# High and low products of a graph attention kernel in PSUM banks of their own

**Trace summary.** How to read it: one execution, slowest core, us unless ns; L and a number is a source line. 1 busy time by engine, 2 the same in 40 slices (tenths; PEclk the granted TensorE clock), 3 DMA queues, 4 the chain that set the end, 5 groups by cost and what they waited for, 6 DMA issues and landing times.

```text
span 996.4 us, 22165 instructions
## 1 busy us (share of the span) xinstructions
PE 977.3 (98%) x8587; PEld 868.7 (87%) x8587; DVE 734.8 (74%) x1367; ACT 87.0 (9%) x213; POOL 139.5 (14%) x262
## 2 busy tenths in 40 slices
PE   5999999999999999999999999999999999999997
PEld 4887888888888888888888888888888888888886
DVE  6998999977776678767776678767776678767511
ACT  5887600000000000000000000000000000000000
POOL 0310012111101111111111110111111110100000
PEclk9998999999999999999999999999999999999999
DMA  9999299998898888988898888888898888850000
GB/s 297 204 213 221 55 218 222 222 219 173 165 186 163 161 164 176 177 161 163 166 185 162 160 164 178 174 160 163 168 182 163 161 164 179 171 123 11 21 11 12
DMA packets 64486, 160.34 MB, mean 161 GB/s; under 512 B 6608, under 2 KB 31568, under 8 KB 64464
## 3 DMA queue, kind: packets, MB, share of 16 engines
q0 software_dynamic: 36864, 134.23, 70.4%
q1 hardware_dynamic: 26624, 24.91, 8.3%
q10 hardware_dynamic: 976, 0.92, 0.4%
HBM read 285.87 MB, written 8.39 MB: 295 GB/s over the span
## 4 chain that ended last, share of the span: by engine, by line
PE 97%; DVE 1%; ACT 1%; DMA 0%; issue 0%; ACTq 0%
PE acc L402 45%; PE acc L399 45%; PE acc L360 5%; PE turn_acc L352 1%; DMA g_mem<-x 0%; DVE stats L584 0%; ACT late L483 0%; ACT y_t L490 0%; DVE mean_var L587 0%; DVE late L632 0%; ACT g_mem L494 0%; DVE turned L647 0%; PE side_acc L388 0%; ACT std L478 0%; DVE late L789 0%
## 5 line engine op out<-in xcount | busy, mean ns | idle before, releaser
L402 PE MATMUL acc<-g_mem,turned 128*128 128x258 f16 x4096 | 896.2, 273 | 0.2 <-DVE g_mem L769 0.2
L399 PE MATMUL acc<-g_mem,turned 128*128 128x256 f16 x4096 | 896.0, 273 | 0.0
L402 PEld LDWEIGHTS acc<-g_mem,turned 128*128 128x128 fp8e4 x4096 | 401.3, 98 | 51.0 <-DVE g_mem L765 0.9
L399 PEld LDWEIGHTS acc<-g_mem,turned 128*128 128x128 fp8e4 x4096 | 401.3, 98 | 46.9
L687 DVE TENSOR_SCALAR mask<-raw 128x2048 fp8e4<-128x2048 bf16 x256 | 294.3, 1212 | 0.0
L692 DVE STREAM_TRANSPOSE turned<-mask 128x512 int32<-128x512 int32 x256 | 245.5, 1015 | 0.0
L247 POOL DMA_DIRECT2D raw<-adj x256 | 138.8, 543 | 736.9 <-DVE mask L687 665.5
L777 DVE COPY e_sums<-acc 128x2 f32<-128x2 f32 x64 | 10.1, 158 | 233.6 <-PE acc L402 233.5
L360 PE MATMUL acc<-w_ext,y_t 128*128 128x258 f32 x256 | 60.3, 389 | 0.9 <-ACT y_t L490 0.9
L360 PEld LDWEIGHTS acc<-w_ext,y_t 128*128 128x128 f32 x256 | 48.4, 194 | 8.0 <-issue 1.2
L789 DVE SCALAR_TENSOR_TENSOR late<-acc,rden,late 128x256 f32<-128x256 f32 x64 | 31.0, 484 | 3.5
(11 more groups left out here) (61 smaller groups left out, 99.2 us busy)
## 6 DMA issues: line engine op xcount, KB each, us to landing
raw<-adj POOLq DMA_DIRECT2D x256, 512.0 KB, 9.2
late<-x SPq DMA_DIRECT2D x64, 128.0 KB, 7.6
out<-late SPq DMA_DIRECT2D x64, 128.0 KB, 6.9
g_mem<-x SPq DMA_DIRECT2D x15, 512.0 KB, 9.2
g_mem<-x ACTq DMA_DIRECT2D x1, 256.0 KB, 4.0
g_mem<-x SPq DMA_DIRECT2D x1, 256.0 KB, 3.6
w_ext<-L_gnn_W_fc ACTq DMA_DIRECT2D x1, 256.0 KB, 6.0
wa_b<-L_gnn_w_att ACTq DMA_DIRECT2D x1, 256.0 KB, 7.1
```

Source lines behind the costliest of these rows:

```text
L399: return nc.tensor.matmul(acc[:, bank, 0:D], turned_t, low[:, t], start=False, stop=False)
L402: return nc.tensor.matmul(acc[:, bank, 0:D + 2], turned_t, high_e[:, t], start=(t == 0), stop=(t == NT - 1))
```

**Timings so far.**

- time, median of 3 runs: 997.61 us (997.32 to 998.98)
- time of the profiled execution: 998.11 us
- its span in the profile: 996.4 us
- TensorE products busy: 977.3 us, 98% of the span
- VectorE busy: 734.8 us, 74%
- ScalarE busy: 87.0 us, 9%
- TensorE's share of the chain that ended last: 97%
- mean granted TensorE clock: 0.996

**Task.**

```python
h = jnp.maximum(_layernorm(x, axis=-1), 0.0)
# _L0_gnn_ref(h, A, W_fc, b_fc, w_att, b_att):
H = h @ W_fc + b_fc
s_src = H @ w_att[:d]
s_dst = H @ w_att[d:]
scores = s_src[:, None] + s_dst[None, :] + b_att
scores = jnp.where(A > 0, scores, NEG_INF)
alpha = softmax(scores, axis=1)
x = x + alpha @ H
```

**Modification.** The low products get four banks of their own, `low_acc`; the four banks that two small tiles of the first stage held become views of them. In a row tile of the ring all 64 high products come first, then the 64 low ones. A new semaphore, `summed_high`, is raised after the last high product. The epilogue takes the denominators on it, adds the scaled high sums to the residual in a new eighth step, and waits for `summed` only in front of its last operation, which adds the scaled low sums. The first three row tiles, whose products come in pieces, keep high and low products in turn, into separate banks. TensorE waits for `g_mean_ready` (the mean row copied out of the bank that is reused) before row tile 3.

```diff
-EPI_STEPS = 7
+EPI_STEPS = 8
...
-        turn_acc = ctx.enter_context(nc.psum_tensor("turn_acc", [P, 2, 512], F32))
-        side_acc = ctx.enter_context(nc.psum_tensor("side_acc", [P, 2, 512], F32))
+        low_acc = ctx.enter_context(nc.psum_tensor("low_acc", [P, RING, 512], F32))
+        turn_acc, side_acc = low_acc[:, 0:2], low_acc[:, 2:4]
...
-                def low_product():
-                    return nc.tensor.matmul(acc[:, bank, 0:D], turned_t, low[:, t], start=False, stop=False)
...
-                if t == 0:
-                    high_product()
-                    return low_product()
-                low_product()
-                return high_product()
+            def low_product(bank, slot, t):
+                return nc.tensor.matmul(low_acc[:, bank, 0:D], turned_tile(slot, t), low[:, t], start=(t == 0), stop=(t == NT - 1))
+
+            def high_product(bank, slot, t):
+                return nc.tensor.matmul(acc[:, bank, 0:D + 2], turned_tile(slot, t), high_e[:, t], start=(t == 0), stop=(t == NT - 1))
...
                 def row_tile(i, bank, slot):
                     pe.wait_ge(transposed, F * (i + 1))
                     wait(pe, out_ready, i - RING + 1)
                     pe.nop(nofuse=True)
                     for t in range(NT):
-                        mm = products(bank, slot, t)
+                        mm = high_product(bank, slot, t)
+                    mm.then_inc(summed_high, 1)
+                    for t in range(NT):
+                        mm = low_product(bank, slot, t)
                     mm.then_inc(summed, 1)
 
+                pe.wait_ge(g_mean_ready, 1)
                 for i in range(FIRST_ROWS, RING):
...
-                dve.wait_ge(summed, i + 1)
+                dve.wait_ge(summed_high, i + 1)
                 nc.vector.tensor_copy(e_sums[:], acc[:, n, D:NE]).then_inc(epi_step, 1)
...
                 dve.wait_ge(epi_step, EPI_STEPS * i + 7)
+                nc.vector.scalar_tensor_tensor(base, acc[:, n, 0:D], rden[:, 0:1], base,
+                                               ALU.mult, ALU.add).then_inc(epi_step, 1)
+                dve.wait_ge(epi_step, EPI_STEPS * i + 8)
                 wait(dve, stored[n], 16 * w)
-                nc.vector.scalar_tensor_tensor(y_out[:, n], acc[:, n, 0:D], rden[:, 0:1], base,
+                dve.wait_ge(summed, i + 1)
+                nc.vector.scalar_tensor_tensor(y_out[:, n], low_acc[:, n, 0:D], rden[:, 0:1], base,
                                                ALU.mult, ALU.add).then_inc(out_ready, 1)
```

More of the change, by code:

```diff
@@ L214, in build @@
         transposed = sem("transposed")
+        summed_high = sem("summed_high")
         summed = sem("summed")
@@ L393, in _, with turned_tile @@
             mm.then_inc(g_mean_psum, 1)
-            def products(bank, slot, t):
-                turned_t = at[:, slot, t // PACK, :, t % PACK]
-                def low_product():
-                    return nc.tensor.matmul(acc[:, bank, 0:D], turned_t, low[:, t], start=False, stop=False)
-                def high_product():
-                    return nc.tensor.matmul(acc[:, bank, 0:D + 2], turned_t, high_e[:, t], start=(t == 0), stop=(t == NT - 1))
-                if t == 0:
-                    high_product()
-                    return low_product()
-                low_product()
-                return high_product()
+            def turned_tile(slot, t):
+                return at[:, slot, t // PACK, :, t % PACK]
+            def low_product(bank, slot, t):
+                return nc.tensor.matmul(low_acc[:, bank, 0:D], turned_tile(slot, t), low[:, t], start=(t == 0), stop=(t == NT - 1))
+            def high_product(bank, slot, t):
+                return nc.tensor.matmul(acc[:, bank, 0:D + 2], turned_tile(slot, t), high_e[:, t], start=(t == 0), stop=(t == NT - 1))
             def direct_products():
@@ L422, in direct_products @@
                         for t in range(begin, end):
-                            mm = products(row, row, t)
+                            mm_high = high_product(row, row, t)
+                            mm_low = low_product(row, row, t)
                         if end == NT:
-                            mm.then_inc(summed, 1)
+                            mm_high.then_inc(summed_high, 1)
+                            mm_low.then_inc(summed, 1)
                 def row_tile(i, bank, slot):
```

**After the run.** The changed kernel takes 994.72 us (median of 16 runs, 994.13 to 996.58), the kernel before 997.44 us (16 runs beside them, 996.67 to 998.98). The profiled execution took 995.35 us, its span is 993.6 us.

What follows compares the result with a forecast made beforehand. TensorE was taken to bound the stretch changed, at an unchanged pace, with the last row tile's epilogue alone setting the end: 997.61 - 1.34 = 996.27 us, predicted as 996.3 us, range 995.2 to 997.6 us.

Steps and rivals of the forecast that it cites:

- the products keep their pace in the new order and in banks of their own: TensorE's row tiles: 8,192 products at the old pace, since both products of a tile loaded weights before, at 98 ns.
- the added VectorE operation costs nothing: Row tile epilogues: about 0.48 us more per row tile, some 31 us in all, inside 233.6 us that VectorE waits anyway.
- the epilogue of the last row tile alone sets the gain: End of kernel: all VectorE operations but the final one run during the last low products; final one starts 1.34 us earlier.
- the last store follows it: End of kernel: the last store follows the final VectorE operation, so the end also comes 1.34 us earlier.
- The way to the other side: Row tile products: unbroken runs to one bank pace worse; 1 ns each costs 8.2 us, about 1004.5 us; chance of slower 0.10.

**Why the prediction was wrong.**

The kernel became 2.7 us faster (997.44 to 994.72 us, ratio 0.9977, 0.9970 to 0.9983), where 1.34 us were forecast. **The main cause is the last store, in two parts: it is issued 1.34 us sooner behind the last product, because the denominators are taken while low products run, and sooner by that much it no longer meets a transfer of instructions, so that it lands 1.7 us after its issue and not 3.2 us.**

- That the products keep their pace in the new order and in banks of their own was right: 1,828 products in the 200 us from 500 to 700 us, before and after, and loads of 98 ns. With the order and the banks kept but the denominators taken late, the count was the same, and the time was 996.84 us against 997.34 us, not told apart from the kernel before.
- That the added VectorE operation costs nothing was right: VectorE had 5.8 us more to do in those 200 us, and TensorE's idle time in front of its high products, all of it waiting for VectorE, stayed at 0.2 us.
- That the epilogue of the last row tile alone sets the gain, and that it is 1.34 us, was right as far as the issue of the last store: 1.85 us behind the first operation that waits for the last product before, 0.51 us now.
- **The step that failed was "the last store follows it", which took the time from the store's issue to the end as fixed.** It was 4.1 us before and 2.5 us after. In the kernel before, a 16 KB transfer on the DMA queue that the profile calls "instruction" runs from 993.0 to about 994.3 us. The packets of the last store start 0.1 us behind it, and a sixteenth of the store waits until the transfer is over and is through only at 995.1 us. In the changed kernel the store is through before that transfer starts, at 992.9 us. In the changed kernel with three VectorE operations that nothing needs put in front of the last one, 1.02 us long, the store met the transfer again (landing 3.8 us), and the time was 997.44 us, all of the gain gone. With seven, 2.35 us long, the store came behind the transfer (landing 1.7 us), and the time was 997.28 us: 1.33 us more of delay for nothing.
- The transfer belongs to TensorE's way out of the row tiles, a branch that took 3.7 to 3.8 us in the two kernels, with one such transfer in it and the next some 0.7 us behind it. With TensorE made to wait for its own last product before it took that branch, in the kernel before, both transfers came later, the store lay between them and landed in 1.7 us with the old epilogue; the time was 995.82 us beside 996.92 us. With the same wait in the changed kernel, the first transfer fell just ahead of the store, which then took 2.4 us, and the time was 995.67 us beside the same 996.92 us; TensorE's branch ended at 993.5 us there, 0.3 us behind the landing, so that not all of this loss is the store's. A wait behind the branch moved nothing: transfer and store met as before (3.4 us, 997.65 us).
- The way to the other side, a worse pace of products that go to one bank in unbroken runs, did not show; the count of products denies it.

What could have been seen ahead: the median landing of the stores on the page was 6.9 us, from the stretch in which adjacency loads fill the DMA engines. The last store had them almost to itself, and yet took 3.2 us, nearly twice the 1.7 us of the stores just before it, which were issued under the same quiet. The view of the six stores that the kernel before issued from 920 us on says so:

```profile
DMA to landing us min/median/max: 1.7/1.7/3.2
```

That difference was a price that a moved store could save.

The Trainium skill's page "Runtime: NRT & Kernel Launch", section "Instruction fetch mechanics", says that a sequencer refills its instructions in blocks of 16 KiB over a DMA queue of its own, fetches the next block while it runs the present one, and that a taken branch whose target lies outside the two blocks at hand can't go on until the target's block is fetched. The traces agree: 16 KB a transfer, one within the branch of 3.7 us, the next some 0.7 us behind it, even when TensorE stands waiting there. The section calls the cost of crossing a block mostly hidden. Here a transfer cost 1.5 us, as a delay of another engine's store, and the measurement decides.

That a single one of the 16 DMA engines was held is read from the amount that straggles, 8.4 KB, and from its time: in the three traces in which transfer and store start within 0.2 us of each other (the kernel before, the same with TensorE's wait behind the branch, and the changed kernel with three operations put in), the rest begins where the transfer ends, at 994.3, 995.4 and 994.0 us. No row shows the engine's number, so this step is argued and not shown. Nor was it tried to end the program without these transfers.

**What to carry to other kernels.**

At the end of a kernel, follow the last store past its issue: compare its time to landing with that of the stores shortly before it, and look for the instruction queue's 16 KB transfers in the same microsecond. Here they came with TensorE's branch out of its long loop, which it took 1.9 us ahead of the end of its products, and one of them delayed SyncE's last store by 1.5 us. In the changed kernel one microsecond of delay put in front of the last store cost 2.7 us, and 1.33 us more cost nothing. To price such a change, take the time from issue to landing from a store that met nothing, and from one that did.

**What the runs showed of the hardware that was not expected.**

TensorE's sequencer goes into the branch about 1.9 us ahead of the end of its products (988.5 us, while VectorE sees the last product at 990.46 us), and the branch takes 3.7 us; in front of the branch a wait for its own products moved its start to 991.8 us, where the last product was seen at 991.81 us, and it still took 3.3 us. A store of 128 KB landed in 1.7 us with the DMA engines free, and in 2.3 to 3.8 us when a 16 KB instruction transfer, which lasts 0.9 to 1.6 us, was under way as its packets started or began 0.2 us behind the first of them.

The profiled executions differ in when the granted clock rises after the first row products. At 95 us it was still at half, 1.2 GHz, in the profiled execution of the kernel before with TensorE's wait in front of the branch (window and its length, then the busy time and the number of products, of weight loads, of VectorE's instructions, and so on, the granted clock third from the end):

```profile
95.00:96.00 1.00, 1.00 (x6) 0.69 (x5) 1.00 (x4) 1.00 (x3) 0.00 (x0) 0.50 1.04 217
```

and at full, 2.4 GHz, in that of the kernel before:

```profile
95.00:96.00 1.00, 1.00 (x12) 0.90 (x10) 1.00 (x3) 1.00 (x4) 0.00 (x0) 1.00 1.07 227
```

Six products start in that microsecond at the half clock, twelve at the full one. TensorE had waited 1.12 us before its first row product in the one, 0.17 us in the other. That wait alone does not set the moment: in the changed kernel with seven idle operations put in at its end it was 1.12 us too, and from 94 to 95 us the clock was already at full, with twelve products started. What sets it was not tested.
